# A fused feed-forward, window attention, feed-forward kernel: query heads from f16 parts of a scaled fold, and a new order for the last groups

## The chip, the cores and the metric

The kernel runs on one NeuronCore of a Trainium2 chip. TensorE does the matrix products (PE in the profile, with its weight loads as PEld), VectorE is DVE, ScalarE is ACT, GpSimd is POOL, and SyncE (SP) issues most transfers. The metric is the device time of one launch in microseconds (us), the median of several runs. TensorE's clock has two levels here, 1.2 and 2.4 GHz; the profile shows which one was granted as a share of 2.4 GHz.

## The reference, cut to what matters

```python
x = x + 0.5 * ffn(layernorm(x))        # x: 32 sequences of 256 tokens, 128 channels
x = x + attn(layernorm(x))
x = x + 0.5 * ffn(layernorm(x))
# ffn: xr, xk = mixes of x and the token before it (mu_r, mu_k)
#      sigmoid(xr @ W_r.T) * (relu(xk @ W_k.T) ** 2 @ W_v.T)
# attn: rms_norm, 16 heads of 64, windows of 32 queries over 64 keys,
#       softmax, each head times sigmoid(xn @ W_gates + b_gates), then @ W_out
```

## The kernel before, in words

All 8192 tokens stay in SBUF as x. They are taken in 16 groups of 512 tokens (4 tiles of 128, called quads where attention is meant). The program is unrolled: `each_slot` calls `slot(g, s, quads)` for s = -1 to 15 on every engine, and each engine has its own hand-written order of work; semaphores (`wait_ge`) tie the engines together, and each engine works strictly through its own list. Slot s holds the attention of group s, the first feed-forward layer of groups s+2 and s+3, and the second layer of groups s-1 and s-2.

The query and key weights of a head are folded into one 128x128 matrix in the prologue (`folded_qk` on PE, `folded_out` on ACT, `fold_low` on DVE): `fold_qk[0]` holds its rounded value in fp32r, `fold_qk[1]` what is left over. The normalised tokens zT are split in the same manner (`z_split`: zT_hi, zT_lo). For each head `query_head` issues three matmuls of 512 columns (L324, L325, L326) into one of PSUM's banks 2 to 5, and ACT's `query_out` (L635) copies the bank to `t`. The same four banks then take the products of attention (`products`, L396 and L401), so `products` of a quad waits until the four heads of this quad are copied out. Each quad has four heads of the next group.

A quad q of a slot runs on PE as: `scores` (L554), `factor` (L372), `output` of the quad before (L379), the shift (L578), four query heads, one or two pieces of the feed-forward layers (`units`: `turn` L275, `ffn_r` and `ffn_v` L300), `products` (L396, L401), perhaps `ffn_k_split` (L290 to L293), and the next scores. The next scores go on top of a mask that ACT writes into PSUM (`masks`, L763, semaphore s_mask) after the heads' copies. On ACT a quad is: perhaps `normalise` (L664), `high` (L671), two exponentials (L781), perhaps `key_high` (L612), four `query_out`, perhaps `turned_z`, `turned`, `tanh`, then `masks`, then `products_out` (L676). On DVE it is `maxima` (L1122 to L1131), `by_factor` (L912), `low` (L916), `output_sum` (L920), `sums` (L1141 to L1153), with the statistics of three groups interleaved in quad 1 (L846 to L872); `gated` (L885) of the second layer stands ahead of the last part of these statistics.

In the prologue ACT goes from `weights_out` (L644) over the normalising of group 1 (L730) to `folded_out` (L650), the turned group 1 (L603), `scaled_weights(2)` (L640), `folded_out(1)`, two more `weights_out` and `turned_z` (L622); the first head needs zT. In slot 15 there are no heads and fewer pieces, and the `epilogue` finishes group 14's second layer in full tiles and group 15's in halves. `stay_awake` issues matmuls on zeros.

## Time and profile before

| | |
|---|---|
| median of 3 runs | 848.93 us (848.09 to 849.24) |
| the profiled execution, its own time | 849.89 us |
| its span, first to last instruction | 848.1 us |
| mean granted clock of TensorE | 0.992 |

The profile is of one execution. A row of the timeline gives start, length, engine, line, operation, tiles and count; idle time before it stands in brackets with what ended it. Equal instructions that follow one another are one row, whose length runs from the first start to the last end. Ends of matmuls are modelled, so the distance between starts says how fast PE goes. The kernel's line numbers are those of the profile.

### The profile page before, as it was taken

To read this page: it belongs to the slowest core of one execution; us is meant where nothing else is said; L and a number is where in the kernel's file an instruction comes from. 1 tells how busy PE (TensorE), PEld (TensorE's weight loads), DVE (VectorE), ACT (ScalarE), POOL (GpSimd) and SP (SyncE) were. 2 spreads that over 40 slices of the span, in tenths; PEclk is the share of its full clock that TensorE was granted. 3 is DMA by queue.
4 is the path that set the end of the run, shared out by engine and by line. 5 is a ranking of instruction groups with operands and counts; after the bars stand their busy time and mean duration, and the time that the engine had idled before them with its cause. 6 is when DMAs were issued, how large, how long until landed. Compare 5 with 4: busy or idle time off the path is not lost.

```text
span 848.1 us, 17629 instructions
## 1 busy us (share of the span) xinstructions
PE 822.7 (97%) x6633; PEld 585.7 (69%) x6635; DVE 729.5 (86%) x2177; ACT 636.4 (75%) x1262; POOL 131.8 (16%) x118
## 2 busy tenths in 40 slices
PE   8989999999999999999999999999999999999877
PEld 5757666776777677677777667767776776676555
DVE  6888898988889898888989888898888888887886
ACT  5658779687877968787796877779687777866552
POOL 0010101212122121212212121221212122010100
PEclk9999999999999999999999999999999999999989
DMA  9200000000000000000000000000000000000000
GB/s 268 81 26 1 25 2 17 9 14 26 14 25 2 25 13 14 26 13 26 2 20 19 14 25 14 26 1 15 25 14 25 14 26 1 21 18 13 1 13 26
DMA packets 19300, 20.30 MB, mean 24 GB/s; under 512 B 2064, under 2 KB 13328, under 8 KB 19216
## 3 DMA queue, kind: packets, MB, share of 16 engines
q1 hardware_dynamic: 18640, 19.17, 7.2%
q8 instruction: 53, 0.87, 0.4%
q14 instruction: 31, 0.25, 0.1%
q10 hardware_dynamic: 576, 0.01, 0.0%
HBM read 6.85 MB, written 4.19 MB: 13 GB/s over the span
## 4 chain that ended last, share of the span: by engine, by line
PE 69%; DVE 17%; ACT 11%; issue 1%; DMA 0%; POOL 0%; DVEq 0%; ACTq 0%
PE ps L379 20%; PE ps L554 11%; PE ps L300 6%; PE ps L396 5%; PE ps L324 5%; PE ps L325 5%; PE ps L326 5%; ACT t L635 4%; DVE m_half L1122 3%; ACT P_hi L671 3%; PE ps L578 2%; PE ps L401 2%; PE ps L372 2%; ACT P L781 2%; DVE shift_rows L1131 2%
## 5 line engine op out<-in xcount | busy, mean ns | idle before, releaser
L379 PE MATMUL ps<-fold_vo,U 128*128 128x128 f32 x2048 | 243.0, 277 | 0.0
L379 PEld LDWEIGHTS ps<-fold_vo,U 128*128 128x128 f32 x2048 | 238.4, 193 | 6.6 <-issue 3.5
L671 ACT ACTIVATE P_hi<-P 128x512 f16<-128x512 f32 x128 | 78.5, 631 | 118.1 <-DVE P L912 116.7
L676 ACT ACTIVATE U<-ps 128x512 f32<-128x512 f32 x256 | 132.3, 616 | 19.4 <-PE ps L401 19.4
L635 ACT ACTIVATE t<-ps 128x512 f32<-128x512 f32 x256 | 140.3, 606 | 7.5 <-PE ps L326 2.5
L1122 DVE TRANSPOSE_TENSOR_REDUCE m_half<-ps 128x16 f32<-128x512 f32 x128 | 89.5, 710 | 43.6 <-PE ps L554 36.1
L554 PE MATMUL ps<-t,zT 128*32 128x512 f32 x1024 | 124.4, 603 | 1.3 <-ACT ps L763 0.6
L324 PE MATMUL ps<-zT_hi,fold_qk_lo 128*128 128x512 f32 x256 | 101.2, 395 | 0.8 <-DVE zT_lo L896 0.8
L325 PE MATMUL ps<-zT_lo,fold_qk_hi 128*128 128x512 f32 x256 | 101.0, 394 | 0.0
L326 PE MATMUL ps<-zT_hi,fold_qk_hi 128*128 128x512 f32 x256 | 100.9, 394 | 0.0
L916 DVE TENSOR_TENSOR P_lo<-P,P_hi 128x1024 f16<-128x1024 f32 x64 | 78.1, 1221 | 24.8 <-ACT P_hi L671 24.8
L1141 DVE TRANSPOSE_TENSOR_REDUCE d_half<-P 128x16 f32<-128x512 f32 x128 | 82.9, 686 | 0.0
L912 DVE TENSOR_TENSOR P<-P,ps 128x512 f32<-128x512 f32 x128 | 81.8, 680 | 0.9 <-PE ps L372 0.9
L781 ACT ACTIVATE P<-ps 128x512 f32<-128x512 f32 x128 | 69.2, 593 | 14.7 <-PE ps L578 13.8
L763 ACT ACTIVATE ps<-cst 128x512 f32<-128x512 f32 x126 | 71.1, 611 | 0.0
L1208 POOL TENSOR_TENSOR xk<-yT 128x512 f32<-128x512 f32 x29 | 30.1, 1040 | 244.2 <-DVE zT_lo L896 145.6
L554 PEld LDWEIGHTS ps<-t,zT 128*32 128x32 f32 x1024 | 27.0, 110 | 59.4 <-issue 51.2
L1224 POOL TENSOR_TENSOR x<-x,tanh_r 128x512 f32<-128x512 f32 x28 | 35.6, 1273 | 183.6 <-DVE nbias L872 139.3
L1213 POOL TENSOR_TENSOR xk_lo<-xk,xk_hi 128x512 fp32r<-128x512 f32 x27 | 34.6, 1280 | 154.1 <-DVE x L920 154.1
L324 PEld LDWEIGHTS ps<-zT_hi,fold_qk_lo 128*128 128x128 f32 x256 | 48.4, 189 | 13.4 <-issue 1.0
L325 PEld LDWEIGHTS ps<-zT_lo,fold_qk_hi 128*128 128x128 f32 x256 | 48.3, 189 | 11.1
L326 PEld LDWEIGHTS ps<-zT_hi,fold_qk_hi 128*128 128x128 f32 x256 | 48.3, 189 | 10.7
(136 smaller groups left out, 1261.7 us busy)
## 6 DMA issues: line engine op xcount, KB each, us to landing
z_own<-z_parts SPq DMA_DIRECT2D x16, 256.0 KB, 2.3
out_dram<-x SPq DMA_DIRECT2D x15, 256.0 KB, 2.3
z_prev<-z_parts SPq DMA_DIRECT2D x16, 192.0 KB, 2.6
t<-in_L_attn_W_qkv_dram SPq DMA_DIRECT2D x3, 512.0 KB, 5.9
z_prev<-z_parts SPq DMA_DIRECT2D x16, 48.0 KB, 2.2
x<-in_L_attn_x_dram SPq DMA_DIRECT2D x2, 256.0 KB, 3.2
t<-in_L_attn_W_out_dram SPq DMA_DIRECT2D x1, 512.0 KB, 8.2
cst<-in_constants_dram SPq DMA_DIRECT2D x1, 280.0 KB, 6.2
```

The source lines that it names most:

```text
L324: mm(ps[:, bank, :], fold_qk[1][:, h, :], zT_hi[:, :], start=True, stop=False)
L325: mm(ps[:, bank, :], fold_qk[0][:, h, :], zT_lo[:, :], start=False, stop=False)
L326: mm(ps[:, bank, :], fold_qk[0][:, h, :], zT_hi[:, :], start=False, stop=True).then_inc(s_t, 1)
L379: op = mm(ps[:, bank, 0:128], U[:, h, :, :].rearrange("p b q -> p (b q)"), fold_vo[:, h, :], start=(h == 0), stop=(h == HEADS - 1))
L554: op = mm(S[32 * j:32 * j + 32, i, :], zT[own][:, keys:keys + 32], t[own][:, :, 32 * b:32 * b + 32], start=False, stop=True, skip_group_ch ...
L635: act.activation(t[gg % 2][:, h, :], ps[:, bank, :], ACT.Copy).then_inc(s_tev, 1)
L671: act.activation(P_hi[:, i, :], P[quad % 2][:, i, :], ACT.Copy).then_inc(s_phi, 1)
L676: act.activation(U[:, :, b, :], prod(b).rearrange("p (h q) -> p h q", q=WINDOW), ACT.Copy).then_inc(s_uev, 1)
L781: act.activation(P[(q + 1) % 2][:, i, :], S[:, i, :], ACT.Exp).then_inc(s_exp, 1)
L912: dve.tensor_tensor(half, half, ps[:, bank, :], ALU.mult).then_inc(s_pn, 1)
L1122: op = dve.tensor_reduce(m_half[:, HEADS * i:HEADS * i + HEADS], S[:, i, :].rearrange("p (h n) -> p h n", n=32), AX.X, ALU.max, negate=Tru ...
L1141: op = dve.tensor_reduce(d_half[:, HEADS * i:HEADS * i + HEADS], P[(q + 1) % 2][:, i, :].rearrange("p (h n) -> p h n", n=32), AX.X, ALU.ad ...
```

## The change

Four edits:

1. `fold_qk`, `zT_hi` and `zT_lo` become f16. So that the fold fits, it is multiplied by a number found on the chip, and `query_out` divides by it: its activation gets `scale=fold_unscale[:, 0:1]`, a value per partition read from SBUF.
2. The number comes from the sum of squares: four more activations on ACT (`folded_squares`), a matmul of 4 columns against `ones` on PE, and three small operations on DVE, all in the prologue. `folded_out` waits for it.
3. In a slot, DVE's `mix(1, g - 2)` now stands ahead of `low(quad)` also in slot 15.
4. In slot 15 the rest of the statistics (`pending`) goes from quad 2 into the epilogue, and the epilogue's order on PE, ACT and DVE changes: group 14's second layer comes after the last output product is issued, and the two `stay_awake` of the epilogue go.

```diff
-        fold_qk = [sb(n, [128, HEADS, 128], f32r) for n in ("fold_qk_hi", "fold_qk_lo")]
+        fold_qk = [sb(n, [128, HEADS, 128], f16) for n in ("fold_qk_hi", "fold_qk_lo")]
...
-        zT_hi = sb("zT_hi", [128, GROUP], f32r)
-        zT_lo = sb("zT_lo", [128, GROUP], f32r)
+        zT_hi = sb("zT_hi", [128, GROUP], f16)
+        zT_lo = sb("zT_lo", [128, GROUP], f16)
...
 (PE, epilogue)
                 factor(7, last)
-                turn(0, y[1], s_yTp[1], gg + 1, s_y[1], s_yT[1])
                 output(6, last - 1)
                 products(last)
-                ffn_k(7, 1, gg)
-                ffn_r(0, 1, gg)
+                turn(0, y[1], s_yTp[1], gg + 1, s_y[1], s_yT[1])
                 turn_half(1, 0)
                 output(6, last)
+                ffn_k(7, 1, gg)
                 k_half(1, 0)
+                ffn_r(0, 1, gg)
                 r_half(2, 0)
+                turn_half(5, 1)
                 ffn_v(3, 1, gg)
                 v_half(4, 0)
-                stay_awake(2, 6)
-                turn_half(5, 1)
-                stay_awake(2, 5)
...
 (PE, prologue)
                 folded_qk(1)
+                pe.wait_ge(s_squares, 4)
+                take(6)
+                mm(ps[:, 6, 0:4], ones[:, :], squares[:, :], start=True, stop=True).then_inc(s_squaresum, 1)
+                holder[6] = (s_scale, 1)
                 turn(6, y[0], s_yTp[0], 2, s_y[0], s_yT[0])
...
 (ACT)
-                act.activation(t[gg % 2][:, h, :], ps[:, bank, :], ACT.Copy).then_inc(s_tev, 1)
+                act.activation(t[gg % 2][:, h, :], ps[:, bank, :], ACT.Copy, scale=fold_unscale[:, 0:1]).then_inc(s_tev, 1)
...
+            def folded_squares(hb):
+                act.wait_ge(s_fold, hb + 1)
+                for odd in range(2):
+                    unread = (xr, xk, kact, tanh_r)[2 * hb + odd][1]
+                    act.activation(unread[:, :].rearrange("p (j c) -> p j c", c=128), fold_bank(2 * odd + hb), ACT.Square,
+                                   accum_out=squares[:, 2 * hb + odd:2 * hb + odd + 1]).then_inc(s_squares, 1)
...
 (DVE, epilogue)
                 by_factor(7, last)
+                together(*pending)
+                low(last)
+                together(last_statistics(0))
+                normalised_half(0)
+                output_sum(6, last - 1)
                 dve.wait_ge(s_yT[1], gg + 1)
...
-                low(last)
                 mix(1, gg)
-                together(last_statistics(0))
-                normalised_half(0)
-                output_sum(6, last - 1)
                 mix_half(0)
                 output_sum(6, last)
                 together(last_statistics(1))
                 normalised_half(1)
+                mix_half(1)
                 gated(3, 1, gg)
...
 (DVE, prologue)
+                dve.wait_ge(s_squaresum, 1)
+                together(link(dve.tensor_reduce(square_sum[:, :], ps[:, 6, 0:4], AX.X, ALU.add)))
+                together(link(dve.tensor_scalar(fold_scale[:, :].bitcast(i32), square_sum[:, :].bitcast(i32), -0.5,
+                                                float(0x5F3759DF + (14 << 23)), ALU.mult, ALU.add)))
+                dve.reciprocal(fold_unscale[:, :], fold_scale[:, :]).then_inc(s_scale, 1)
                 together(linked(scale_and_bias(8, 12)))
```

Where the instructions stand: first ACT's list in the prologue, before the change, from the last `weights_out` of the key weights to the third scaling of weights.

```order
L644 ACTIVATE t<-ps 128x512 [waits s_tr] x2
L730 ACTIVATE y<-x,nbias,nscale 128x128 [waits s_norm1]
L730 ACTIVATE y<-x,nbias,nscale 128x128 x3
L650 ACTIVATE fold_qk_hi<-ps 128x4x128 [waits s_fold]
L650 ACTIVATE fold_qk_hi<-ps 128x4x128
L603 ACTIVATE yT<-ps 128x2x256 [waits s_yTp1,s_mix1]
L640 ACTIVATE t<-t,gam 128x1024 [waits s_wv]
```

The same stretch of ACT's list after the change.

```order
L651 ACTIVATE t<-ps 128x512 [waits s_tr] x2
L665 ACTIVATE xr,squares<-ps 128x512 [waits s_fold]
L665 ACTIVATE xk,squares<-ps 128x512
L665 ACTIVATE kact,squares<-ps 128x512 [waits s_fold]
L665 ACTIVATE tanh_r,squares<-ps 128x512
L747 ACTIVATE y<-x,nbias,nscale 128x128 [waits s_norm1]
L747 ACTIVATE y<-x,nbias,nscale 128x128 x3
L658 ACTIVATE fold_qk_hi<-ps,fold_scale 128x4x128 [waits s_scale,s_fold]
L658 ACTIVATE fold_qk_hi<-ps,fold_scale 128x4x128
L610 ACTIVATE yT<-ps 128x2x256 [waits s_yTp1,s_mix1]
L647 ACTIVATE t<-t,gam 128x1024 [waits s_wv]
```

Four activations now stand ahead of group 1's normalising and of all that follows it on ACT. Next, DVE in slot 15's quad 2, before the change: what follows the low part of P.

```order
L916 TENSOR_TENSOR P_lo<-P,P_hi 128x1024 [waits s_phi]
L870 SCALAR_TENSOR_TENSOR nscale<-rt,nscale 128x12 [waits s_link]
L868 TENSOR_TENSOR rt<-nscale 128x12 [waits s_link]
L869 SCALAR_TENSOR_TENSOR rt<-rt,ra 128x12 [waits s_link]
L870 SCALAR_TENSOR_TENSOR nscale<-rt,nscale 128x12 [waits s_link]
L868 TENSOR_TENSOR rt<-nscale 128x12 [waits s_link]
L869 SCALAR_TENSOR_TENSOR rt<-rt,ra 128x12 [waits s_link]
L870 SCALAR_TENSOR_TENSOR nscale<-rt,nscale 128x12 [waits s_link]
L872 SCALAR_TENSOR_TENSOR nbias<-mean_var,nscale 128x12 [waits s_link]
L920 TENSOR_TENSOR x<-x,ps 128x128 [waits s_out]
L1141 TENSOR_REDUCE d_half<-P 128x16 [waits s_exp] x2
```

After the change the same place reads as follows; the eight small operations stand behind the epilogue's two products with the factor.

```order
L935 TENSOR_TENSOR P_lo<-P,P_hi 128x1024 [waits s_phi]
L939 TENSOR_TENSOR x<-x,ps 128x128 [waits s_out]
L1171 TENSOR_REDUCE d_half<-P 128x16 [waits s_exp] x2
L1175 TENSOR_TENSOR den<-d_half 128x16 [waits s_link]
L1176 SCALAR_TENSOR_TENSOR den<-gate,den 128x16 [waits s_link]
L1178 RECIPROCAL f_full<-den 128x16 [waits s_link]
```

The sums of the last quad, on which the last factor waits, have lost eight operations ahead of them.

## Rows read from the trace of the kernel before

**Rows 1.** The page: busy time by engine.

```profile
PE 822.7 (97%) x6633; PEld 585.7 (69%) x6635; DVE 729.5 (86%) x2177; ACT 636.4 (75%) x1262; POOL 131.8 (16%) x118
```

**Rows 2.** Timeline of PE: heads, then what follows, quads 1 to 3, and the next slot.

```profile
413.44 0.39 PE L324 MATMUL ps<-zT_hi,fold_qk_lo 128*128 128x512 f32 x1
...
415.98 0.40 PE L326 MATMUL ps<-zT_hi,fold_qk_hi 128*128 128x512 f32 x1
...
417.20 0.39 PE L396 MATMUL ps<-P_hi,z_own 32*128 32x512 f16 x4
...
431.59 1.92 PE L554 MATMUL ps<-t,zT 128*32 128x512 f32 x16
442.20 0.39 PE L396 MATMUL ps<-P_hi,z_own 32*128 32x512 f16 x4
...
481.17 1.92 PE L554 MATMUL ps<-t,zT 128*32 128x512 f32 x16
```

**Rows 3.** Timeline of ACT: copies of four heads and the masks, same quads.

```profile
414.37 2.63 ACT L635 ACTIVATE t<-ps 128x512 f32<-128x512 f32 x4
427.49 2.06 ACT L635 ACTIVATE t<-ps 128x512 f32<-128x512 f32 x4
430.35 1.19 ACT L763 ACTIVATE ps<-cst 128x512 f32<-128x512 f32 x2
439.48 2.09 ACT L635 ACTIVATE t<-ps 128x512 f32<-128x512 f32 x4
```

**Rows 4.** Timeline of all engines: a quad without units; quad 0's copies.

```profile
73.47 0.40 PE L396 MATMUL ps<-P_hi,z_own 32*128 32x512 f16 x4 [0.78 <-ACT t L635]
70.74 2.59 ACT L635 ACTIVATE t<-ps 128x512 f32<-128x512 f32 x4
404.90 0.39 PE L396 MATMUL ps<-P_hi,z_own 32*128 32x512 f16 x4
402.61 2.10 ACT L635 ACTIVATE t<-ps 128x512 f32<-128x512 f32 x4
```

**Rows 5.** Timeline: matmuls on bf16 zeros; activations plain, and with two per-partition values.

```profile
840.61 1.24 PE L269 MATMUL ps<-zeros 128*128 128x512 bf16 x5
...
36.59 0.32 ACT L750 ACTIVATE wk_hi<-ffn_wT 128x128 fp32r<-128x128 f32 x1
36.78 4.16 ACT L635 ACTIVATE t<-ps 128x512 f32<-128x512 f32 x7
...
422.11 1.65 ACT L664 ACTIVATE z<-x,nbias,nscale 128x128 f32<-128x128 f32 x4 [1.16 <-DVE nbias L872]
```

**Rows 6.** Timeline of ACT, PE and DVE in the prologue.

```profile
16.52 2.06 PE L341 MATMUL ps<-t 64*128 64x128 f32 x32
...
19.75 1.14 ACT L640 ACTIVATE t<-t,gam 128x1024 f32<-128x1024 f32 x1
23.63 0.66 PE L275 MATMUL ps<-cst,z 128*128 128x128 f32 x4 [0.51 <-DVE z L991]
26.16 0.50 PE L324 MATMUL ps<-zT_hi,fold_qk_lo 128*128 128x512 f32 x1 [0.78 <-DVE zT_lo L896]
```

**Rows 7.** Timeline of DVE and PE in slot 15 and the epilogue.

```profile
792.02 1.23 DVE L916 TENSOR_TENSOR P_lo<-P,P_hi 128x1024 f16<-128x1024 f32 x1 [0.70 <-ACT P_hi L671]
...
816.21 0.16 DVE L870 SCALAR_TENSOR_TENSOR nscale<-rt,nscale 128x12 f32<-128x12 f32 x1
...
817.73 0.28 DVE L920 TENSOR_TENSOR x<-x,ps 128x128 f32<-128x128 f32 x1
...
821.38 0.80 PE L372 MATMUL ps<-factor_rows,blocks_r 128*128 128x512 f32 x1 [4.42 <-DVE factor_rows L1153]
832.30 3.84 PE L379 MATMUL ps<-fold_vo,U 128*128 128x128 f32 x32
```

**Rows 8.** Windows: length, busy of PE, PEld, DVE, ACT, POOL, granted clock.

```profile
796.60:800.00 3.40, 3.24 (x13) 0.88 (x17) 2.36 (x8) 2.10 (x5) 0.10 (x1) 0.51 0.00 0
...
820.50:827.30 6.80, 5.92 (x27) 5.74 (x27) 5.33 (x9) 1.72 (x4) 0.00 (x0) 0.50 0.08 25
```

More of the change, by code:

```diff
@@ L77, in macaron @@
         wg = sb("wg", [128, 32])
-        fold_qk = [sb(n, [128, HEADS, 128], f32r) for n in ("fold_qk_hi", "fold_qk_lo")]
+        fold_qk = [sb(n, [128, HEADS, 128], f16) for n in ("fold_qk_hi", "fold_qk_lo")]
+        squares = sb("squares", [128, 4])
+        ones = sb("ones", [128, 128])
+        square_sum, fold_scale, fold_unscale = (sb(n, [128, 1]) for n in ("square_sum", "fold_scale", "fold_unscale"))
         fold_vo = sb("fold_vo", [128, HEADS, 128])
@@ L166, in macaron @@
         s_khi, s_klo = ([sem(f"{n}{i + 1}") for i in range(2)] for n in ("s_khi", "s_klo"))
+        s_squares, s_squaresum, s_scale = (sem(n) for n in ("s_squares", "s_squaresum", "s_scale"))
         s_link, s_store = sem("s_link"), sem("s_store")
@@ L648, in folded_out @@
                 act.wait_ge(s_fold, hb + 1)
+                act.wait_ge(s_scale, 1)
                 for odd in range(2):
-                    act.activation(fold_heads(fold_qk[0], odd, hb), fold_bank(2 * odd + hb), ACT.Copy
-                                   ).then_inc(s_foldhi, 1)
+                    act.activation(fold_heads(fold_qk[0], odd, hb), fold_bank(2 * odd + hb), ACT.Copy,
+                                   scale=fold_scale[:, 0:1]).then_inc(s_foldhi, 1)
+            def folded_squares(hb):
[4 more added lines that the diff above has]
+                                   accum_out=squares[:, 2 * hb + odd:2 * hb + odd + 1]).then_inc(s_squares, 1)
             def folded_vo_out(hb, banks):
@@ L696, in tanh_half @@
                     act.activation(tanh_r[0][:, half(h)], ps[:, bank, 0:SEQ], ACT.Tanh, scale=0.5).then_inc(s_eth, 1)
+                high(last)
                 normalise(GROUPS, 1, y[1], gg, s_y[1])
+                products_out(last)
                 turned(0, 1, gg)
-                high(last)
-                products_out(last)
+                turned_half(1, 0)
                 relu(7, 1, gg)
-                tanh(0, 1, gg)
-                turned_half(1, 0)
                 relu_half(1, 0)
                 square_half(0)
+                tanh(0, 1, gg)
                 tanh_half(2, 0)
@@ L727, in prologue @@
                 weights_out(3)
+                folded_squares(0)
+                folded_squares(1)
                 act.wait_ge(s_norm1, 1)
@@ L839, in _ @@
             dve.memset(wg[:, HEADS:], 0.0)
+            dve.memset(ones[:, :], 1.0)
+            dve.memset(squares[:, :], 0.0)
             dve.memset(zeros[:, :], 0.0)
@@ L895, in z_split @@
                 together(link(dve.tensor_copy(zT_hi[:, :], zT[gg % 2][:, WINDOW:])))
-                dve.tensor_tensor(zT_lo[:, :], zT[gg % 2][:, WINDOW:], zT_hi[:, :].bitcast(f32), ALU.subtract
+                dve.tensor_tensor(zT_lo[:, :], zT[gg % 2][:, WINDOW:], zT_hi[:, :], ALU.subtract
                                   ).then_inc(s_zsplit, 1)
@@ L980, in epilogue @@
                                   ALU.add).then_inc(s_x[1], 1)
-                mix_half(1)
                 gated_half(4, 0)
@@ L1008, in fold_low @@
                     dve.wait_ge(s_foldhi, n + 1)
-                    dve.tensor_tensor(fold_heads(fold_qk[1], odd, hb), fold_bank(2 * odd + hb),
-                                      fold_heads(fold_qk[0], odd, hb).bitcast(f32), ALU.subtract).then_inc(s_foldlo, 1)
+                    dve.scalar_tensor_tensor(
+                        fold_heads(fold_qk[1], odd, hb), fold_bank(2 * odd + hb), fold_scale[:, 0:1],
+                        fold_heads(fold_qk[0], odd, hb), ALU.mult, ALU.subtract).then_inc(s_foldlo, 1)
                 dve.wait_ge(s_load0, 16)
@@ L1080, in prologue @@
                 dve.tensor_tensor(wk_lo[:, :], ffn_wT[:, 1, :], wk_hi[:, :].bitcast(f32), ALU.subtract).then_inc(s_wklo, 1)
+            pending = []
             def slot(g, s, quads):
@@ L1164, in slot @@
                     soon = not heads_of(s, q)[1]
+                    if q == 0 and group(s - 2):
+                        mix(1, g - 2)
                     if group(s) and soon:
                         low(quad)
-                    if s == GROUPS - 1 and q == 2:
-                        together(pending)
-                    if q == 0 and group(s - 2):
-                        mix(1, g - 2)
                     if q == 3 and group(s + 3):
@@ L1192, in slot @@
                     elif q == 1:
-                        pending = beside
+                        pending.append(beside)
                     if q == 0 and group(s + 2):
```

## The prediction

> **What bounds the kernel now.** I read the page first: TensorE is busy for 97% of the span [rows 1]. That looks like a kernel in which every faster matmul is a gain. The timelines say otherwise, and the reader should put the two engines side by side. Eleven slots (2 to 12) repeat every 49.58 us; the scores behind quad 2, for one, start at 431.59 and again at 481.17 [rows 2]. In each quad the bank hand-over goes from PE (head) to ACT (`query_out`) to PE (`products`), and the masks that open the next scores come from ACT behind those copies.
>
> How long the hand-over takes is seen where PE has nothing else to do: the copies end at 70.74 + 2.59 = 73.33 and `products` start at 73.47, so 0.14 us [rows 4]. With this number the four quads can be sorted:
>
> - Quad 2 is ACT's. The masks end at 430.35 + 1.19 = 431.54, the scores start 0.05 later [rows 2, 3]. The copies are back to back ahead of the masks: four in 2.06, so one every (2.06 - 0.60)/3 = 0.487.
> - Quad 3: copies end at 441.57, `products` start at 442.20; less the hand-over, 0.49 of slack [rows 2, 3].
> - Quad 0: copies end at 404.71, `products` start at 404.90; 0.05 of slack, again back to back (2.10) [rows 4].
> - Quad 1: the copies take 2.63, one per head of PE, the last ending at 417.00; `products` at 417.20 [rows 2, 3]. Here PE sets the pace.
>
> **The change, part by part.**
>
> *Heads.* From 413.44 to 415.98 eleven steps take 2.54, 231 ns each [rows 2]. A 128x512 matmul in f16 with 128 weights isn't in the trace. Nearest is bf16 on zeros: five in 1.24, so (1.24 - 0.38)/4 = 215 ns [rows 5]. Bounds: 231 (no gain) and 215. I take 215, the same size and also a 16-bit type. Twelve matmuls then save 12 x 0.0155 = 0.19 per quad.
>
> The Trainium skill's page "TensorE: Matmul & The Clock Gate", section "Back-to-back issue gap", puts a sustained stream of 512-column matmuls with their weight loads at about 131 ns. The bf16 row here is at 215, so I keep the row. By the page's figure only quad 1 would gain more, up to 0.25, since the other quads are held by the copies, and the forecast would be some 1.3 us lower.
>
> *Copies.* `query_out` gets a scale read per partition. No 512-column row has this. A plain copy of 128 columns, L750, starts at 36.59 and the next at 36.78, 0.19 later. With two such values, scale and bias, four activations of 128 columns come in 1.65; the last is between 0.35 and 0.50 long, so one comes every 0.38 to 0.43: 0.19 to 0.24 over the plain one, 0.10 to 0.12 for each value, of which a little may be the other function [rows 5]. I take 0.09, on the spacing too, a little under what the four in a row give. Bounds: 0 (hidden under the activation before) and 0.12.
>
> The Trainium skill's page "ScalarE: Activation LUTs", section "What ACT_TABLE_LOAD costs", says that each per-partition pointer operand adds about 93 ns. It is a rule against this change, and the rows come out at the same size.
>
> Per slot, with 0.09 (four copies 0.37, counting the longer last one):
>  - Quad 2: all of it stands between exponentials and masks: +0.37. PE's 0.19 is lost in the wait.
>  - quad 3: PE comes 0.19 earlier, the copies 0.37 later, slack 0.49: a wait of 0.07, so -0.12.
>  - quad 0: 0.37 - 0.05 = +0.32; PE's 0.19 is lost.
>  - quad 1: heads -0.17 up to the last one's start, its copy +0.09, slack 0.05: -0.13.
> Sum +0.44, for eleven slots +4.8. Slots 0, 1, 13 and 14 hold quads of the same two kinds: seven with copies back to back (together +2.5) and eight that gain 0.08 to 0.14 or nothing (-0.9): +1.6. The casts of `z_split` stay as they are, one 128x512 pass each.
>
> *Prologue.* The fold's 32 matmuls run from 16.52, the first half to about 17.7, the second to 18.6 [rows 6]. Four squares of about 0.5 spacing then end at 19.8 to 20.3 (the accumulated sum may cost up to 0.1 each), and only then group 1 is normalised, 1.5 to 2.0 later than the end of the fold lets it. Behind it ACT has, in order, this normalising (1.5), two of `folded_out` with a scale (1.15), the turned group (0.5) and the third scaling (1.14); DVE's three operations and PE's small product (19.8 + 1.3 = 21.1) are ready before `folded_out` wants them at 21.3 to 21.8. Scaling starts at 23.0 to 23.4 instead of 19.75: +3.3, PE's transposes and five matmuls on zeros behind it, and z is turned at 26.1 to 26.6 instead of 23.63. That turn had waited 0.51 on DVE, so ACT takes over as what is late. The first head comes at 28.6 to 29.1 instead of 26.16: +2.5 to +2.9 [rows 6]. The 16 heads of the prologue follow PE and give 0.3 back. Term: +2.6; from +2.0 up to +4.5, if PE's idle time after the fold costs it the clock.
>
> *Slot 15, quad 0.* `mix` fills the 0.70 in which DVE waits for P_hi and no longer delays `output_sum` and the key's high part: -0.8. The scores after it fall into 3.4 us at half clock [rows 8], behind a wait of PE for this very stretch of DVE; if the clock then stays up, another 1.6, nearly half of the 3.4.
> *Slot 15, quad 2.* Eight small operations, 816.21 to 817.73, leave the path to the last factor: -1.5, out of PE's wait of 4.42 [rows 7].
> *Epilogue.* From the last factor to the last output product it was 832.30 - 821.38 = 10.9, of which 6.8 at half clock [rows 7, 8]. Now DVE bounds it, each step as long as it was: factor to P 0.5, P 1.2, the eight operations 1.5, P_lo 1.2, the first half's statistics 3.1, normalising and turning 1.1: 8.6, so -2.3; with half clock during the output product (7.1 instead of 3.6) only -0.6. After it the old order stays, but mixing ahead of `gated` gives 0.3; without the matmuls on zeros up to 0.5 may be lost in short matmuls at half clock.
> Tail: -6.4 with the clock full, -2.4 with it halved as before. PE still idles 4.4 - 1.5 = 2.9 ahead of the factor, so I take about the middle, -4.5.
>
> Sum: 4.8 + 1.6 + 2.6 - 4.5 = +4.5 on the profiled execution's 849.89. It lies 0.96 above the median, so I put the sum on the median: 848.93 + 4.5 = 853.4 us.
>
> **Rivals.**
>
> A. The scale is free on the spacing (0 instead of 0.09). Then quads 3 and 1 give 0.19 each, quad 0 its slack of 0.05, quad 2 nothing: -0.42 per slot, -6.1 in all, and 848.9 - 6.1 + 2.6 - 4.5 = 840.9, faster. It decides below about 0.05 per copy, where the slot's sum changes sign. Against it: two values per partition slow four activations in a row, not only a single one [rows 5]. Chance 0.12.
>
> B. The signs are as forecast, but the tail gives its whole 6.4 and the copies cost 0.07 each: slot sum +0.2, 848.9 + 3.0 + 2.6 - 6.4 = 848.1, between 845 and 850.6. Chance 0.18.
>
> C. f16 heads run at 231 ns like before. Then quads 3 and 1 give nothing: +0.73 per slot, +8 and +2.5 for the rest, 848.9 + 10.5 + 2.6 - 4.5 = 857.5. The bf16 row speaks against it. Chance 0.05.
>
> D. The clock falls in the prologue, where ACT now keeps PE idle for about 3 us after the fold, and again in the tail: +4.5 there and -2.4 here, 857.4. It fell before with PE idle for 4.42 ahead of the last factor, and in slot 15's quad 0 with less idle time than that [rows 7, 8]. Chance 0.10.
>
> **How the numbers follow.** The forecast's own case (851 to 856) has 0.55. With C and D up to 858.5, B down to 845, about 0.84 lies in 845 to 858.5; A is left out. Faster than 847.2 (0.2%, which is about what a measurement of this kernel can tell from no change): A, and half of B, 0.21. Within 0.2%: 0.09. Slower: 0.70.
>
> **What would show it.** L635's successor at about 0.69 each; spacing 0.58 in quads 2 and 0; head matmuls 0.215 apart; waits of PE at L396's successor on `t` in quads 0 and 2; slots of 50.0; the first head near 28.9; the last factor's wait near 2.9. The forecast is wrong if the copies keep 0.487, if the slot falls under 49.58, or if the tail alone outweighs 9 us.

## The result: 855.47 us, slower, as forecast in sign, 2 us more than forecast

| | before | after |
|---|---|---|
| median | 848.93 us (848.09 to 849.28, 7 runs) | 855.47 us (852.81 to 857.93, 7 runs) |
| the profiled execution: its time, its span | 849.89, 848.1 | 855.14, 853.4 |
| mean granted clock, profiled execution | 0.992 | 0.991 |

The ratio is 1.0081, with a 95% interval of 1.0064 to 1.0099. One thing is new at once: the kernel after scatters four times as much as the one before, and by its clock. The run at 0.997 took 852.8, three at 0.991 took 855.0 to 855.5, three at 0.989 took 857.4 to 857.9.

### The profile page after: what moved, and what is told of

It reads as the page before. It is cut to its first block, busy times and chain, and to the rows that moved or that the text cites. A ratio compares the mean times of both kernels' runs of the same rounds, so it can differ in the third digit from the quotient of the medians.

```text
span 853.4 us, 17629 instructions
## 1 busy us (share of the span) xinstructions
PE 813.3 (95%) x6625; PEld 514.6 (60%) x6626; DVE 730.6 (86%) x2182; ACT 656.4 (77%) x1270; POOL 132.8 (16%) x118
## 4 chain that ended last, share of the span: by engine, by line
PE 59%; ACT 20%; DVE 19%; issue 2%; DMA 0%; DVEq 0%; ACTq 0%
PE ps L384 18%; PE ps L561 10%; ACT t L642 8%; PE ps L401 5%; PE ps L305 5%; ACT P L798 4%; PE ps L329 3%; DVE m_half L1152 3%; PE ps L330 3%; PE ps L331 3%; ACT P_hi L686 3%; PE ps L406 2%; PE ps L377 2%; PE ps L585 2%; DVE shift_rows L1161 2%
## 5 line engine op out<-in xcount | busy, mean ns | idle before, releaser
L642 ACT ACTIVATE t<-ps,fold_unscale 128x512 f32<-128x512 f32 x256 | 158.2, 700 | 2.2 <-PE ps L331 2.0
L1152 DVE TRANSPOSE_TENSOR_REDUCE m_half<-ps 128x16 f32<-128x512 f32 x128 | 89.4, 709 | 50.3 <-PE ps L561 43.9
L329 PE MATMUL ps<-zT_hi,fold_qk_lo 128*128 128x512 f16 x256 | 98.5, 385 | 0.8 <-DVE zT_lo L915 0.8
L330 PE MATMUL ps<-zT_lo,fold_qk_hi 128*128 128x512 f16 x256 | 97.6, 381 | 0.0
L331 PE MATMUL ps<-zT_hi,fold_qk_hi 128*128 128x512 f16 x256 | 97.5, 381 | 0.0
L401 PE MATMUL ps<-P_hi,z_own 32*128 32x512 f16 x512 | 50.7, 378 | 16.8 <-ACT t L642 16.5
L401 PE MATMUL ps<-P_hi,z_prev 32*128 32x512 f16 x512 | 50.6, 374 | 0.0
L329 PEld LDWEIGHTS ps<-zT_hi,fold_qk_lo 128*128 128x128 f16 x256 | 25.1, 98 | 41.3 <-issue 17.9
```

Source lines behind the costliest of these rows:

```text
L329: mm(ps[:, bank, :], fold_qk[1][:, h, :], zT_hi[:, :], start=True, stop=False)
L330: mm(ps[:, bank, :], fold_qk[0][:, h, :], zT_lo[:, :], start=False, stop=False)
L331: mm(ps[:, bank, :], fold_qk[0][:, h, :], zT_hi[:, :], start=False, stop=True).then_inc(s_t, 1)
L401: mm(prod(b), sides[i][r, q, low, :], P_hi[r, i, :], start=(low == 0 and i == 0), stop=False)
L642: act.activation(t[gg % 2][:, h, :], ps[:, bank, :], ACT.Copy, scale=fold_unscale[:, 0:1]).then_inc(s_tev, 1)
L1152: op = dve.tensor_reduce(m_half[:, HEADS * i:HEADS * i + HEADS], S[:, i, :].rearrange("p (h n) -> p h n", n=32), AX.X, ALU.max, negate=Tru ...
```

## The profile after

The page's busy times by engine, to be put beside [rows 1].

```profile
PE 813.3 (95%) x6625; PEld 514.6 (60%) x6626; DVE 730.6 (86%) x2182; ACT 656.4 (77%) x1270; POOL 132.8 (16%) x118
```

PE works 9 us less and ACT 20 us more, and the span is 5.3 longer. The groups of instructions (count, busy, mean ns, idle before) say where: the copies of the heads, and PE's products, which wait for them.

```profile
L642 ACT ACTIVATE t<-ps,fold_unscale 128x512 f32<-128x512 f32 x256 | 158.2, 700 | 2.2 <-PE ps L331 2.0
L401 PE MATMUL ps<-P_hi,z_own 32*128 32x512 f16 x512 | 50.7, 378 | 16.8 <-ACT t L642 16.5
```

Next PE's timeline: the first and last of twelve matmuls of quad 0's heads, then the products of quads 0 and 2, and the scores behind quads 2, 3, 0, 1 and 2.

```profile
406.81 0.39 PE L329 MATMUL ps<-zT_hi,fold_qk_lo 128*128 128x512 f16 x1
...
409.19 0.38 PE L331 MATMUL ps<-zT_hi,fold_qk_hi 128*128 128x512 f16 x1
...
410.83 0.40 PE L401 MATMUL ps<-P_hi,z_own 32*128 32x512 f16 x4 [0.37 <-ACT t L642]
...
435.86 0.40 PE L401 MATMUL ps<-P_hi,z_own 32*128 32x512 f16 x4 [0.50 <-ACT t L642]
...
437.75 1.92 PE L561 MATMUL ps<-t,zT 128*32 128x512 f32 x16
450.51 1.93 PE L561 MATMUL ps<-t,zT 128*32 128x512 f32 x16
463.10 1.92 PE L561 MATMUL ps<-t,zT 128*32 128x512 f32 x16
475.46 1.92 PE L561 MATMUL ps<-t,zT 128*32 128x512 f32 x16
487.72 1.92 PE L561 MATMUL ps<-t,zT 128*32 128x512 f32 x16
```

The heads are (409.19 - 406.81)/11 = 0.216 us apart. The slot is 487.72 - 437.75 = 49.97. And ACT's copies in quad 0, of the same heads:

```profile
408.26 2.43 ACT L642 ACTIVATE t<-ps,fold_unscale 128x512 f32<-128x512 f32 x4
```

The spacing is (2.43 - 0.70)/3 = 0.577, against 0.487 before [rows 3]; the copies end at 410.69, and `products` start 0.14 later, the same hand-over as in [rows 4].

*The prologue* on PE, from the fold's products to the first head:

```profile
16.32 2.06 PE L346 MATMUL ps<-t 64*128 64x128 f32 x32
20.01 0.39 PE L485 MATMUL ps<-squares,ones 128*128 128x4 f32 x2 [1.63 <-ACT tanh_r L665]
21.53 0.66 PE L280 MATMUL ps<-cst,y 128*128 128x128 f32 x4 [1.13 <-ACT y L747]
...
24.21 1.75 PE L339 MATMUL ps<-cst,t 128*128 128x128 f32 x8
25.80 1.24 PE L274 MATMUL ps<-zeros 128*128 128x512 bf16 x5
26.88 0.60 PE L280 MATMUL ps<-cst,z 128*128 128x128 f32 x4
...
29.35 0.39 PE L329 MATMUL ps<-zT_hi,fold_qk_lo 128*128 128x512 f16 x1 [0.78 <-DVE zT_lo L915]
```

z's turning at 26.88 waits for nothing: PE itself is late. Its eight transposes start at 24.21, right behind ACT's third scaling (22.98 for 1.17), as they did before; but they take 1.75 at half clock instead of 1.09. On ACT the squares bring a second instruction each:

```profile
17.53 0.60 ACT L665 ACTIVATE xr<-ps 128x512 f32<-128x512 f32 x1 [1.29 <-PE ps L346]
18.03 0.19 ACT L665 ACTIVATION_READ_ACCUMULATOR xr<-ps 128x1 f32 x1
18.12 0.59 ACT L665 ACTIVATE xk<-ps 128x512 f32<-128x512 f32 x1
```

*Slot 15 and the epilogue*, PE with two rows of DVE: the second scores, the last factor, the last two output products, the last turning, the last sum of x. First the rows of before that the sums below use (second and third scores, last sum of x), then after:

```profile
797.48 3.17 PE L554 MATMUL ps<-t,zT 128*32 128x512 f32 x16
808.44 1.92 PE L554 MATMUL ps<-t,zT 128*32 128x512 f32 x16
845.42 0.42 DVE L960 TENSOR_TENSOR x<-x,tanh_r 128x256 f32<-128x256 f32 x1
```

```profile
805.49 1.92 PE L561 MATMUL ps<-t,zT 128*32 128x512 f32 x16
826.59 0.51 PE L377 MATMUL ps<-factor_rows,blocks_r 128*128 128x512 f32 x1 [2.89 <-DVE factor_rows L1183]
826.94 5.36 PE L384 MATMUL ps<-fold_vo,U 128*128 128x128 f32 x32
835.87 3.84 PE L384 MATMUL ps<-fold_vo,U 128*128 128x128 f32 x32 [0.35 <-ACT U L691]
841.47 0.89 DVE L888 SCALAR_TENSOR_TENSOR rt<-rt,ra 128x2 f32<-128x2 f32 x1
844.62 0.56 PE L418 MATMUL ps<-cst,y 128*128 128x128 f32 x2 [2.28 <-DVE y L956]
850.67 0.42 DVE L979 TENSOR_TENSOR x<-x,tanh_r 128x256 f32<-128x256 f32 x1
```

Windows (length, busy of PE, PEld, DVE, ACT, POOL, granted clock) at the three places where the clock was at 1.2 GHz and the kernel waited for PE:

```profile
22.10:25.50 3.40, 3.29 (x11) 1.77 (x11) 3.12 (x14) 3.35 (x6) 0.72 (x1) 0.51 0.98 269
827.70:831.10 3.40, 3.40 (x19) 3.40 (x17) 3.16 (x12) 2.36 (x5) 1.09 (x1) 0.50 0.02 5
844.70:848.10 3.40, 3.40 (x16) 3.31 (x17) 2.36 (x5) 0.39 (x1) 0.00 (x0) 0.51 0.00 0
```

From the two profiles the 5.3 us of span divide without a rest (in us, from start to start):

| stretch | before | after | difference | forecast |
|---|---|---|---|---|
| start to the scores ahead of slot 0 | 43.91 | 47.01 | +3.10 | +2.6 |
| from there to the scores of slot 15's quad 0 (785.59; 794.69) | 741.68 | 747.68 | +6.00 | +6.4 |
| from there to the last factor | 35.79 | 31.90 | -3.89 | -2.3 to -3.9 |
| last factor to the last sum of x | 24.04 | 24.08 | +0.04 | -0.1 to -2.5 |
| to the end | 2.7 | 2.7 | +0.05 | 0 |

## The experiments

Twelve kernels, each timed against the kernel before on the same chip. Times are medians.

| run | base and edit | us | before | ratio (95%) |
|---|---|---|---|---|
| e1 | after, constant in query_out | 843.93 | 848.36 | 0.9946 (0.9933 to 0.9958) |
| e2 | before + tail | 844.78 | 848.36 | 0.9963 (0.9951 to 0.9976) |
| e3 | before + value per partition | 859.10 | 848.36 | 1.0129 (1.0114 to 1.0145) |
| e4 | before + f16 heads | 843.18 | 848.36 | 0.9931 (0.9918 to 0.9945) |
| e5 | after, unscaled in zT | 845.09 | 848.48 | 0.9956 (0.9944 to 0.9968) |
| e6 | before + f16 heads + tail, fixed scale | 840.80 | 848.48 | 0.9911 (0.9898 to 0.9924) |
| e7 | after + zeros in the prologue | 854.12 | 848.48 | 1.0069 (1.0052 to 1.0087) |
| e8 | e5, one square | 842.48 | 848.48 | 0.9927 (0.9914 to 0.9939) |
| e9 | e6 + zeros at two places of the tail | 839.21 | 848.29 | 0.9891 (0.9879 to 0.9904) |
| e10 | e8 + the same zeros | 840.51 | 848.29 | 0.9912 (0.9900 to 0.9924) |
| e11 | after + the same zeros | 854.96 | 848.29 | 1.0068 (1.0050 to 1.0086) |
| e12 | e9 + zeros at a third place | 838.45 | 849.01 | 0.9875 (0.9859 to 0.9891) |

### The copies and the heads: e1, e3, e4

e3, the value per partition alone:

```diff
+        one = sb("one", [128, 1])
...
+            dve.memset(one[:, :], 1.0)
...
-                act.activation(t[gg % 2][:, h, :], ps[:, bank, :], ACT.Copy).then_inc(s_tev, 1)
+                act.activation(t[gg % 2][:, h, :], ps[:, bank, :], ACT.Copy, scale=one[:, 0:1]).then_inc(s_tev, 1)
```

> The kernel before with one thing changed: query_out multiplies by a value per partition (ones). f32r heads, old prologue, old tail. Theory: +0.37 in quad 2, +0.32 in quad 0, +0.04 in quad 1 (slack 0.05 against 0.09), nothing in quad 3 (slack 0.49): the slot goes from 49.58 to about 50.3, 8 us over eleven slots and about 2.5 in the others: 859.4. Rival 1 (the value costs nothing on the spacing): 848.9. Rival 2 (the loss per copy is only hidden work except ahead of the masks, quad 2 alone): +0.37 per slot, about 854.5.

e4, f16 alone:

```diff
-        fold_qk = [sb(n, [128, HEADS, 128], f32r) for n in ("fold_qk_hi", "fold_qk_lo")]
+        fold_qk = [sb(n, [128, HEADS, 128], f16) for n in ("fold_qk_hi", "fold_qk_lo")]
...
-        zT_hi = sb("zT_hi", [128, GROUP], f32r)
-        zT_lo = sb("zT_lo", [128, GROUP], f32r)
+        zT_hi = sb("zT_hi", [128, GROUP], f16)
+        zT_lo = sb("zT_lo", [128, GROUP], f16)
```

> The kernel before with one thing changed: fold_qk, zT_hi and zT_lo are f16, without any scale, so the parts of the fold are coarser. Plain copies, old prologue, old tail. Theory: heads 216 ns apart instead of 231, 0.19 a quad, of which quads 3 and 1 give 0.19 each, quad 0 its slack of 0.05 and quad 2 nothing: slot 49.15, in all -6.1: 842.8. Rival 1 (every quad gives its 0.19, 56 or so quads): 838.5, slot 48.8. Rival 2 (the copies hold all quads, nothing is gained): 848.9.

Measured: +10.7 us for the one, -5.2 for the other. The scores behind quad 2 in two slots that follow each other, first e3, then e4:

```profile
385.80 1.92 PE L555 MATMUL ps<-t,zT 128*32 128x512 f32 x16
...
436.13 1.92 PE L555 MATMUL ps<-t,zT 128*32 128x512 f32 x16
```

```profile
427.88 1.92 PE L554 MATMUL ps<-t,zT 128*32 128x512 f32 x16
...
477.03 1.92 PE L554 MATMUL ps<-t,zT 128*32 128x512 f32 x16
```

Slots of 50.33 and 49.15. Over all slots in the middle they come to 50.32 and 49.17; 50.3 and 49.15 were expected. The two medians come out within 0.4 us of the theory's 859.4 and 842.8. The groups' rows for the copies, e3 and then e4:

```profile
L636 ACT ACTIVATE t<-ps,one 128x512 f32<-128x512 f32 x256 | 161.3, 698 | 2.7 <-PE ps L327 2.1
```

```profile
L635 ACT ACTIVATE t<-ps 128x512 f32<-128x512 f32 x256 | 138.0, 609 | 4.0 <-PE ps L326 1.9
```

By quads (from one scores to the next, worked out from their starts) the two edits can be followed apart and together (the last column is the mean over the middle slots):

| | quad 3 | quad 0 | quad 1 | quad 2 | slot |
|---|---|---|---|---|---|
| before | 12.91 | 12.27 | 12.49 | 11.91 | 49.58 |
| f16 alone (e4) | 12.76 | 12.19 | 12.30 | 11.90 | 49.17 |
| value per partition alone (e3) | 12.94 | 12.56 | 12.55 | 12.28 | 50.32 |
| after | 12.76 | 12.59 | 12.36 | 12.26 | 49.97 |
| forecast, after less before | -0.12 | +0.32 | -0.13 | +0.37 | +0.44 |
| found, after less before | -0.15 | +0.32 | -0.13 | +0.35 | +0.39 |

Quad 2 gains nothing from f16 and takes the whole price of the copies; quad 3 is the other way round.

e1 takes the value out of the kernel after:

```diff
-                act.activation(t[gg % 2][:, h, :], ps[:, bank, :], ACT.Copy, scale=fold_unscale[:, 0:1]).then_inc(s_tev, 1)
+                act.activation(t[gg % 2][:, h, :], ps[:, bank, :], ACT.Copy, scale=2.0 ** -16).then_inc(s_tev, 1)
```

> The kernel after, with one thing changed: query_out multiplies by a constant written in the instruction (2^-16) instead of a value per partition. The fold is still scaled by the number found on the chip, so the output is off by a constant factor inside the scores. Theory (the per-partition value costs about 0.09 us on every copy, and only in quads 0 and 2 is that late, while f16 heads give back in quads 3 and 1): the copy's mean falls from 700 to about 606 ns, PE's 16.5 us of waits at the products shrink to under 4, the slot falls from 49.97 to about 49.15, and with slots 0, 1, 13 and 14 the time falls by 12 us, to about 843.3. Rival 1 (f16 heads give nothing because the copies set the pace everywhere, so only the 6 us of loss go back): 849.5, slot 49.57. Rival 2 (the value per partition is innocent; the loss comes from the prologue, the clock or the new order): 855.5, slot 49.97.

This kernel leaves out the right scale, so its result is not the reference's; its time is what matters. Measured 843.93, slots of 49.17, copies of 610 ns: 11.5 less than the kernel after, where 12 were expected. By the profiles, 11.61 of it lie between the scores ahead of slot 0 and those of slot 15's quad 0 (736.07 instead of 747.68). The rest is the clock's: the prologue had two stretches at half clock, brought the first head at 30.86 and came out 1.5 longer, and from the last factor to the last sum of x it took 22.71 instead of 24.08. A constant in the instruction costs nothing here.

### The tail: e2

Edits 3 and 4 of the change, on the kernel before; their diff is the one shown of the change.

> The kernel before with edits 3 and 4 alone (mix ahead of low in slot 15, the statistics moved, the epilogue's new order). Theory (read from the two traces: between the start of slot 15 and the end the new order gives 3.8 us, after losing about 1.7 at half clock behind the last output product): 848.9 - 3.8 = 845.1, same prologue, slot 49.58. The prediction's own term, -4.5, gives 844.4. Rival 1 (the clock falls in the epilogue as it did before, so only 2.4 are given): 846.5. Rival 2 (the tail's gain in the kernel after was only work pushed out of it by the later start of slot 15, and alone it gives nothing): 848.9.

Measured 844.78: 3.6 less. Rival 2 falls, the gain stands alone. The five executions lie apart, though: three at 844.6 to 844.8, one at 846.5, and the profiled one, at 847.0, is the slowest. PE and DVE in it, last factor and last sum of x:

```profile
818.42 0.50 PE L372 MATMUL ps<-factor_rows,blocks_r 128*128 128x512 f32 x1 [2.90 <-DVE factor_rows L1155]
...
842.50 0.42 DVE L958 TENSOR_TENSOR x<-x,tanh_r 128x256 f32<-128x256 f32 x1
```

From one to the other 24.08, exactly as in the kernel after, against 845.42 - 821.38 = 24.04 before. So here the epilogue's new order had given nothing yet: what the tail gained in this execution lies ahead of the last factor, and it is 2.2 us (33.59 from the scores of slot 15's quad 0, against 35.79 before and 31.90 in the kernel after). The 1.7 between e2 and the kernel after are the second scores of slot 15. They ran at half clock in e2, with the new order, and at full clock in e3, with the old one:

```profile
795.63 3.60 PE L552 MATMUL ps<-t,zT 128*32 128x512 f32 x16
```

```profile
807.12 1.92 PE L555 MATMUL ps<-t,zT 128*32 128x512 f32 x16
```

From the scores of quad 0 to the last factor, e3 took 34.21. So the new order is worth 2.3 at full clock (34.21 - 31.90) and 2.2 at half (35.79 - 33.59), and the other 1.6 of the kernel after's 3.89 are a stretch at half clock that before had there and after had not. The order alone does not decide that.

### The prologue: e7 and e6

```diff
                 folded_qk(1)
+                stay_awake(7, 6)
                 pe.wait_ge(s_squares, 4)
...
                 holder[6] = (s_scale, 1)
+                stay_awake(7, 5)
                 turn(6, y[0], s_yTp[0], 2, s_y[0], s_yT[0])
```

> The kernel after with eleven more matmuls on zeros in the prologue: six between the fold's products and the product with ones, five between that and the turning of group 1, where PE idled 1.63 and 1.13 us before TensorE's clock fell to half for 3.4 us. Theory (ACT's longer list sets +2.5 of the 3.2 us by which the first head is late, the half clock the rest, since the eight transposes and five matmuls on zeros ahead of z's turning take 2.7 us there and the turning waits for nothing else): first head at about 28.7 instead of 29.35, time 854.8. Rival 1 (the clock is the main part of the prologue's term; in some executions it is at half for two such stretches): the first head comes at 27.5 or earlier and the median falls by 2 or more, to 853 or less. Rival 2 (ACT alone sets it, the clock is no matter, or the zeros only delay): first head 29.3 or later, 855.5 or more.

The granted clock of this window is full, and the transposes take 1.09 instead of 1.75:

```profile
18.00:30.00 12.00, 10.01 (x77) 5.95 (x74) 8.59 (x35) 10.43 (x23) 1.04 (x1) 1.00 0.65 177
```

```profile
24.79 1.09 PE L339 MATMUL ps<-cst,t 128*128 128x128 f32 x8 [0.94 <-ACT t L649]
...
29.28 0.39 PE L329 MATMUL ps<-zT_hi,fold_qk_lo 128*128 128x512 f16 x1 [0.79 <-DVE zT_lo L917]
```

The first head at 29.28 looks like rival 2. But in this execution all of the prologue came later: ACT's first square started at 18.12, not 17.53. From the first square to the first head it is 11.16 instead of 11.82: -0.66, as the theory had it, and PE waits for ACT again. Counted from the end of the fold's products, the scores ahead of slot 0 came 25.33 later before, 28.63 after, and 27.97 here (46.94 - 18.97). So in these profiles ACT's longer list costs 2.64, the forecast's 2.6, and the clock 0.66 on top. The time, 854.12, is 1.35 under the kernel after; with runs from 852.6 to 857.5 that shows no more than that it isn't slower. Rival 1 falls: the clock is the smaller part.

e6 leaves the squares away: f16 heads, new tail, and a fixed scale.

```diff
-                    act.activation(fold_heads(fold_qk[0], odd, hb), fold_bank(2 * odd + hb), ACT.Copy
+                    act.activation(fold_heads(fold_qk[0], odd, hb), fold_bank(2 * odd + hb), ACT.Copy, scale=2.0 ** 16
                                    ).then_inc(s_foldhi, 1)
...
-                act.activation(t[gg % 2][:, h, :], ps[:, bank, :], ACT.Copy).then_inc(s_tev, 1)
+                act.activation(t[gg % 2][:, h, :], ps[:, bank, :], ACT.Copy, scale=2.0 ** -16).then_inc(s_tev, 1)
```

> The kernel before with f16 heads, the new tail and a fixed scale: folded_out and fold_low multiply by 2^16, query_out by 2^-16, both constants in the instruction; no squares, no product with ones, no wait on a scale. Theory (terms add: f16 heads -5.2 as measured alone, the tail -3.6 as measured alone, a constant costs nothing): 848.4 - 8.8 = 839.6, slot 49.17, first head at 26.3. Against the run with the fixed unscaling but the squares left in (843.9) this isolates the squares in the prologue: 843.9 - 839.6 = 4.3, where the prediction had 2.6. Rival 1 (the prologue's squares cost what the prediction said, 2.6): 841.3. Rival 2 (the squares are nearly hidden and the gains don't add): 843.

Measured 840.80, first head at 26.15, slots of 49.18. It is 3.1 under e1, between theory (4.3) and rival 1 (2.6); the clock's scatter of about 1 us doesn't let this run decide between them, e7 does. (Its profiled execution had half clock at slot 15's second scores too, as e2's.)

### The scale at another place: e5 and e8

```diff
-                act.activation(zT[gg % 2][:, WINDOW:], ps[:, bank, :], ACT.Copy).then_inc(s_zT, 1)
+                act.activation(zT[gg % 2][:, WINDOW:], ps[:, bank, :], ACT.Copy, scale=fold_unscale[:, 0:1]).then_inc(s_zT, 1)
...
-                together(link(dve.tensor_copy(zT_hi[:, :], zT[gg % 2][:, WINDOW:])))
+                together(link(dve.tensor_scalar(zT_hi[:, :], zT[gg % 2][:, WINDOW:], fold_scale[:, 0:1], None, ALU.mult)))
...
```

> The kernel after, computing the same, with the unscaling at another place: turned_z divides zT once per group (one copy with a value per partition instead of sixteen), z_split multiplies it back while it makes zT_hi and zT_lo, the gate weights take the factor once, and query_out copies plainly. Theory (what costs is the value per partition on sixteen copies, four of them ahead of every hand-over): the run with the fixed constant had slots of 49.17; one value ahead of quad 2's masks adds 0.09, z_split's cast (0.42 on DVE) may become up to 0.3 longer and is hidden: slots of 49.2 to 49.3, 844.5 in all, 843.5 to 846. Rival 1 (z_split on DVE becomes the late one and delays DVE's maxima of the next quad): 0.3 per slot more, 848. Rival 2 (it moves the loss and doesn't remove it): 855.

Measured 845.09, slots of 49.27. Sixteen copies are plain again (611 ns) and one per group carries the value (722 ns, the row below); both rivals fall. `z_split`'s two operations grew by 0.06 us each, from 0.42 and 0.69, which is hidden.

```profile
L629 ACT ACTIVATE zT<-ps,fold_unscale 128x512 f32<-128x512 f32 x16 | 11.6, 722 | 1.3 <-PE ps L280 1.3
```

e8 takes the scale from one bank of four (`folded_squares` for one bank, the constant `13 << 23`).

> The kernel with the unscaling in turned_z, and the scale found from one of the fold's four banks (four heads of sixteen) instead of all: one activation with an accumulated sum instead of four, the other three columns zero, the scale's constant one power of two lower. The scale is another number, and is divided out as before. Theory (each square holds ACT for 0.58 ahead of group 1's normalising, the third scaling and z's turning): the first head comes 1.7 earlier than with four squares, and the time is 1.7 lower than that of the run before it in this list: about 842.8. If PE's idle time after the fold also shrinks below what lets the clock fall, another 0.6 to 1.5: 841.5. Rival (the wait for DVE's three small operations and PE's product takes the place of the squares, as folded_out then has nothing ahead of it but the normalising): only 0.5 lower, 844.

Measured 842.48, 2.6 under e5. The first head comes 9.92 after the first square, against 11.98 in e5: -2.06, of which 0.6 are the clock, which stayed full (eight transposes in 1.09, not 1.70); so three squares give about 1.45, less than the 1.7 of their spacing. ACT waits 0.16 for the scale and PE 1.27 for the bank that the sum held: part of the rival's wait did take their place.

### The clock in the tail: e9 to e12

```diff
+                stay_awake(1, 12)
                 factor(7, last)
...
+                stay_awake(3, 9)
                 turn_half(5, 1)
```

> The kernel with f16 heads, fixed scale and new tail (840.8, with the clock at half for 3.4 us behind the last factor and again behind the turning of the last half), plus matmuls on zeros where PE waits: twelve ahead of the last factor (PE waited 2.90 there) and nine ahead of the last turning (2.28). Theory (in the new tail the half clock costs up to 0.7 ahead of the last output product, which DVE bounds at 8.6 us behind the factor against 9.3 found, and about 1 behind the last half's turning, where the eight matmuls of ffn_v took 1.92 and the path goes through them): factor to last output product 8.6 to 8.8 instead of 9.27, the granted clock full up to the end of the work, 840.8 - 1.6 = 839.2. Rival 1 (DVE and ACT bound the whole tail, the half clock is hidden): 840.8. Rival 2 (the zeros come between what is ready and PE, and delay it): 841.5.

> The kernel with the scale found from one bank and the unscaling in turned_z (842.5), with the same matmuls on zeros in the tail. It computes what the kernel after computes. Theory: 842.5 - 1.6 = 840.9. Rival 1 (half clock hidden): 842.5. Rival 2 (the zeros delay): 843.2.

> The kernel after with the same matmuls on zeros in the tail and nothing else. Its tail gave 3.8 us in the trace where the prediction had 4.5; behind the last output product it was 1.7 slower than before, after the two stay_awake had gone. Theory (the missing part is the clock): from the last output product to the last sum of x 13.3 instead of 14.8, time 855.5 - 1.6 = 853.9. Rival 1 (the new order itself makes this part longer, in DVE's chain of statistics): 14.8 stays, 855.5. Rival 2 (the zeros delay): 856.2.

Measured 839.21, 840.51 and 854.96, where the theory had 839.2, 840.9 and 853.9. The first two fit, but in e9 the theory's path isn't what gave the number:

```profile
810.95 0.50 PE L372 MATMUL ps<-factor_rows,blocks_r 128*128 128x512 f32 x1 [0.20 <-DVE factor_rows L1157]
...
819.44 0.44 PE L413 MATMUL ps<-cst,y 128*128 128x128 f32 x2 [2.43 <-DVE y L937]
819.73 5.44 PE L379 MATMUL ps<-fold_vo,U 128*128 128x128 f32 x32
...
834.87 0.42 DVE L960 TENSOR_TENSOR x<-x,tanh_r 128x256 f32<-128x256 f32 x1
```

The output product behind the factor is at full clock now, PE reaches the turning earlier, waits 2.43 there for DVE, and the clock falls over the next output product (5.44 instead of 3.84). From factor to last sum it is 23.92, in e11 23.88: 0.2 gained at most on the 24.08 of the kernel after, and in e11 15.07 of it lie behind the last output product, where 13.3 were expected. e9's profile was shorter than e6's because slot 0 and slot 15 had no half clock. Only e10's clock stayed full there, though PE waited 2.43 for the same turning, and it is 835.75 - 813.46 = 22.29. e11 fell into two groups: 852.4, 852.4 and 853.4 at clocks of 0.996 and over, 856.5 to 856.8 at 0.991 and 0.992. So I filled the third wait too:

```diff
+                stay_awake(1, 9)
                 turn_half(1, 0)
                 output(6, last)
```

> The fastest kernel so far (f16 heads, fixed scale, new tail, zeros at two places; 839.2) with nine more matmuls on zeros at a third place, ahead of the turning of the last group's first half, where PE waited 2.43 us for y and where the clock fell to half over the last output product in two of the three kernels with zeros. In those profiles the time from the last factor to the last sum of x was 23.9 us, in the one whose clock stayed full 22.3, and without zeros 24.1, before and after the change alike. Theory (only the half clock keeps the new tail from being shorter than the old one, and it follows PE's waits): 22.3 us from factor to last sum, 839.2 - 1.4 = 837.8, with little scatter. Rival 1 (the clock falls elsewhere whatever is done in the tail): 23.9 and 839.2. Rival 2 (the third set of zeros delays the turning): 839.7 or more.

Measured 838.45 (838.20 to 838.58). PE, DVE and the window of the tail:

```profile
811.44 0.50 PE L372 MATMUL ps<-factor_rows,blocks_r 128*128 128x512 f32 x1 [0.20 <-DVE factor_rows L1158]
...
819.93 0.44 PE L413 MATMUL ps<-cst,y 128*128 128x128 f32 x2 [0.48 <-DVE y L938]
820.22 3.81 PE L379 MATMUL ps<-fold_vo,U 128*128 128x128 f32 x32
...
833.73 0.42 DVE L961 TENSOR_TENSOR x<-x,tanh_r 128x256 f32<-128x256 f32 x1
```

```profile
811.40:834.20 22.80, 20.30 (x153) 15.36 (x153) 19.09 (x64) 9.43 (x21) 3.25 (x2) 1.00 0.07 22
```

22.29 from factor to last sum, and hardly any scatter in four executions: rivals 1 and 2 fall. The median is 0.76 under e9's, not 1.4. This is the fastest kernel, 1.25% under the kernel before; its scale is fixed in the program, while e10 (840.5) finds it on the chip.

## Why the prediction was right, and where it missed

- *Heads*, 215 ns: found 216. The Trainium skill's page "TensorE: Matmul & The Clock Gate", section "Wait — 56ns, not 53.3ns?", has 215.7 ns from start to start at 512 columns and full clock; the trace agrees with it. No stretch of heads here came near the 131 ns that the section named in the prediction has; the measurement decides.
- *Copies*, +0.09: found 0.577 against 0.487 on the spacing, 700 against 606 ns on the mean. The page "ScalarE: Activation LUTs" of the Trainium skill, section "What ACT_TABLE_LOAD costs", has about 93 ns for such an operand; the trace agrees, with 94.
- *The slot*: all four quads came out within 0.03 (table above); +0.39 instead of +0.44, so eleven slots gave 4.3 instead of 4.8. The other slots and the rest up to slot 15 gave 6.0 - 4.3 = 1.7, against 1.6.
- *Prologue*, +2.6: mis-sized, found +3.1, and +3.3 from the fold's end. ACT's part was 2.64, as forecast; the missing 0.66 is the half clock behind PE's waits of 1.63 and 1.13. The prediction named it as an upper bound and gave it no share of the term. Its +2.6 was also the upper end of its own sum (+2.5 to +2.9, less 0.3), and the heads of the prologue gave back 0.1, not 0.3 (17.66 from the first head to the scores ahead of slot 0, instead of 17.75).
- *Tail*, -4.5: mis-sized, found -3.8. Slot 15's quad 0 gave 11.89 - 10.80 = 1.1, of which 0.8 are the new order, as forecast (the old order took 11.60 in e3, at full clock); the clock at the second scores gave the other 0.3 and another 1.25 behind it (up to 1.6 forecast); the eight small operations 1.5 (826.59 less the start of the third scores, 815.19, is 11.40, against 821.38 - 808.44 = 12.94 before): 3.9. The order's own part, 2.3, is the forecast's to the tenth. That the clock stayed up was luck: the prediction tied it to PE's wait for this stretch of DVE, but it stayed up in e3 with the long wait and fell in e2 and e6 with the short one. From the factor to the last output product it was 9.28 instead of 10.92, a gain of 1.6 (0.6 to 2.3 forecast). All of that was lost again behind it: 14.80 to the last sum of x instead of 13.12, where the forecast had nearly nothing.
- *What was lost there*: in e12, with the clock full, this part takes 833.73 - 820.22 = 13.51, so the half clock is 1.3 of the 1.7; e1, whose half clock came elsewhere, took 13.54 without any zeros. Another 0.73 is one small operation of DVE, told below; without both it would be 12.8, 0.3 under the old order, which is the forecast's gain from mixing earlier. Ahead of it the old order also ran partly at half clock (6.8 us, [rows 8]), and no run has it there at full clock; so what the new order of the epilogue is worth at equal clock stays open.
- *The median*: the sum had to be put on one. The profiled execution before lay 0.96 over its median, the one after 0.33 under, which makes 1.3 of the 2.1 us by which the forecast was short; the terms make the other 0.8 (+0.5 and +0.7, less 0.4). How far the clock would scatter the kernel after, the prediction did not say at all.

Rival A fell with e3, C with e4. B's tail of 6.4 is not there even with a full clock: in e12, which has three sets of zeros, the time from slot 15's quad 0 to the last sum of x is 31.91 + 22.29, 5.6 less than before. D was right in kind: the clock fell in the prologue and twice in the tail. Its sizes were not: 0.66 in the prologue, not 1.9, and a tail of -3.8, not -2.4, since slot 15's half clock stayed away. The three runs at a clock of 0.989 took its 857.4 and more; no trace of them is kept.

## What to carry to other kernels

Sort the stretches of a loop by who is late in each before pricing an edit: the same two edits gave -0.15, +0.32, -0.13 and +0.35 us in the four quads of a slot, and a faster matmul gave nothing where the copies behind it were late. A scale read per partition belongs on the operation that runs once, not on the sixteen that stand ahead of a hand-over; moving it so gave back 10 us with the same result. When a change opens waits on PE, price a stretch at half clock behind each of them as a bound, not as a certainty: the same order ran with it in one execution and without it in another. Compare medians of several executions, and ask of every term read from two profiles whether the clock was the same in both.

## What the hardware showed that was not expected

- An activation that also sums issues a second instruction, of 0.19 to 0.22 us. It adds 0.08 to 0.10 to the spacing: squares start 0.59, 0.57 and 0.57 apart, against 0.487 for plain copies.
- GpSimd seems to hold up VectorE. In the kernel after GpSimd's square of the last full group falls into the last chain of statistics, and one operation of 2 columns takes 0.89 us instead of 0.16, ending when GpSimd's does:

```profile
841.28 1.06 POOL L1246 TENSOR_TENSOR kact<-kact 128x512 f32<-128x512 f32 x1 [9.09 <-ACT kact L615]
```

  The same pair stands in e12 (825.60 for 1.07, and 825.79 for 0.89), and the operation of 0.89 stands in the profile of every kernel with the new order; with the old one (before, e3, e4) there is none. Before, this chain ran without GpSimd beside it, and its operations on 2 columns took 0.16 to 0.17. No run moved the square away, so the cause is read from the traces and not tested. The Trainium skill's page "GPSIMD Engine Reference", section "Specifications", says that GpSimd shares its SBUF interfaces with VectorE and contends with VectorE's instructions that have two inputs in SBUF or run in a 2-port mode. The row agrees, as the operation held up has two inputs; the size, 0.73 us for one operation of 2 columns, is the trace's. An operation with one input was held up as well: in the first half's chain of the kernel after, at 831.78, a TENSOR_SCALAR of 2 columns takes 0.44 instead of 0.17 and ends when a GpSimd addition of 2.18 us, begun at 830.01, ends. No row shows in which mode it ran.
- Zeros in two of the tail's three waits moved the half clock behind the third in the profiles of e9 and e11; in e10's, with the same zeros, it was gone. With all three filled it was gone too (e12), in one profile, and its four runs lie within 0.4 us of each other. That the third set is needed is likely from e9 and e11, and not shown beyond them.
- A stretch at half clock comes and goes between executions at the same place and behind the same waits. In slot 15 PE waited 1.58 and 0.57 ahead of the second scores both before and in e3; before, they ran at half clock, in e3 at full.
- The programs' start shifts: the fold's products end at 18.38 in the kernel after and at 18.97 in e7, with no edit ahead of them. A prologue is compared from an event inside it.
